# Expert weights split before the expert loop, all four pairs kept on chip, the loop unrolled

### What does this kernel compute?

```python
h = _rmsnorm(x, ln2_w)
probs = softmax(h @ router_w)
topv, topi = top_k(probs, 2)
weights = sum(one_hot(topi, 8) * (topv / sum(topv))[..., None], axis=-2)
gate = einsum('bsd,edm->bsem', h, w_gate)
up = einsum('bsd,edm->bsem', h, w_up)
act = silu(gate) * up * weights[..., None]
moe = einsum('bsem,emd->bsd', act, w_down)
return x + moe
```

### What does the change do?

The fetches of pairs 1, 2 and 3 move into self-attention, behind the fetch of pair 0, each still waiting for the split before it. The splits of pairs 1, 2 and 3 follow attention_out(2), z and attention_out(4) in POOL's order. The split tensors get four slots, so no split waits for a slot. The expert stage has no SP or POOL work on weights any more, and its loop is plain code of 56 units.

```diff
 # self_attention, SP
-            fetch_pair(sp, k, dram, 0)
+            for g in range(PAIRS):
+                fetch_pair(sp, k, dram, g)
 # self_attention, POOL
             attention_out(1)
-            split_pair(pool, k, 0, 0)
+            split_pair(pool, k, 0)
             attention_out(2)
+            split_pair(pool, k, 1)
             attention_out(3)
             z(range(TT))
-            for h in range(4, SA // HELD):
+            split_pair(pool, k, 2)
+            attention_out(4)
+            split_pair(pool, k, 3)
+            for h in range(5, SA // HELD):
                 attention_out(h)
 # fetch_pair
+    if g >= 1:
+        sp.wait_ge(k.split_s, g)
...
 # experts, SP and POOL
-            with sp.Fori(1, PAIRS) as g:
-                sp.wait_ge(k.split_s, g)
-                fetch_pair(sp, k, dram, g)
...
-        @block.gpsimd
-        def _(pool):
-            split_pair(pool, k, 1, 1)
-            with pool.Fori(1, PAIRS // 2) as g:
-                for slot in range(2):
-                    split_pair(pool, k, g * 2 + slot, slot, (down_ps, (g * 2 + slot - 1) * U))
 # experts, PE (ACT and DVE alike)
-            with pe.Fori(0, PAIRS // 2) as g:
...
-                for n in range(2 * U + 2):
-                    if n < 2 * U:
-                        if n % U == 0:
-                            pe.wait_ge(k.split_s, g * 2 + n // U + 1)
-                        gate_up(n)
-                    if n >= 2:
-                        down(n - 2)
+            for n in range(UNITS + 2):
+                if n < UNITS:
+                    gate_up(n)
+                if n >= 2:
+                    down(n - 2)
 # build
-        k.gu_hi, k.gu_lo = (sb(f"gu_{s}", [P, 2, 2, 2 * HID], F32R) for s in ("hi", "lo"))
-        k.dn_hi, k.dn_lo = (sb(f"dn_{s}", [P, 2, SLABS, D], F32R) for s in ("hi", "lo"))
+        k.gu_hi, k.gu_lo = (sb(f"gu_{s}", [P, PAIRS, 2, 2 * HID], F32R) for s in ("hi", "lo"))
+        k.dn_hi, k.dn_lo = (sb(f"dn_{s}", [P, PAIRS, SLABS, D], F32R) for s in ("hi", "lo"))
```

More of the change, by code:

```diff
@@ L1750, in fetch_pair, with split_pair @@
 def fetch_pair(sp, k, dram, g):
+    if g >= 1:
+        sp.wait_ge(k.split_s, g)
     for which, name in enumerate(("L0_ffn_w_gate", "L0_ffn_w_up")):
[L1753 to L1759, removed]
-    pool.wait_ge(k.raw_in, (g + 1) * 48)
[L1762 to L1767, removed]
+        sp.dma_start(k.gu_raw[:, which, :, :], dram[name][2 * g:2 * g + 2, :, :].rearrange("e d m -> d e m")).then_inc(k.raw_in, 16)
+    rows = dram["L0_ffn_w_down"][2 * g:2 * g + 2, :, :].rearrange("e m d -> (e m) d")
+    sp.dma_start(k.dn_raw[:, :, :], rows.rearrange("(s r) d -> r s d", r=P)).then_inc(k.raw_in, 16)
+def split_pair(pool, k, g):
+    pool.wait_ge(k.raw_in, (g + 1) * 48)
+    gu_raw = k.gu_raw[:, :, :, :].rearrange("p a e m -> p a (e m)")
+    pool.tensor_tensor(k.dn_hi[:, g, :, :], k.dn_raw[:, :, :], k.one[:, :].unsqueeze(2).broadcast_to([P, SLABS, D]), ALU.mult)
+    pool.tensor_scalar(k.gu_hi[:, g, :, :], gu_raw, 1.0, 1.0, ALU.mult, ALU.mult).then_inc(k.hi_made, 1)
     pool.wait_ge(k.hi_made, g + 1)
[L1769 to L1772, removed]
+    pool.tensor_tensor(k.gu_lo[:, g, :, :], gu_raw, f(k.gu_hi[:, g, :, :]), ALU.subtract)
+    pool.tensor_tensor(k.dn_lo[:, g, :, :], k.dn_raw[:, :, :], f(k.dn_hi[:, g, :, :]), ALU.subtract).then_inc(k.split_s, 1)
 def experts(nc, k, dram, out):
@@ L1803, in experts @@
         PARTS = (slice(0, SPLIT), slice(SPLIT, P))
+        UNITS = PAIRS * U
         def where(n):
@@ L1837, in weight_row, with gate_up, down @@
                 last.then_inc(w_ps, 1)
+            def gate_up(n):
+                g, c, s = where(n)
+                if n >= 3:
+                    pe.wait_ge(silu_s, n - 2)
+                    pe.wait_ge(weighed_s, n - 2)
+                for which, out in ((0, g_bank[n % 3]), (1, u_bank[n % 3])):
+                    for m, (w, x) in enumerate(((k.gu_hi, k.h2T_hi), (k.gu_hi, k.h2T_lo), (k.gu_lo, k.h2T_hi))):
+                        last = pe.matmul(out[:, :], w[:, g, which, s * P:(s + 1) * P],
+                                         x[:, c * BANK:(c + 1) * BANK], start=m == 0, stop=m == 2)
+                last.then_inc(gu_ps, 1)
+            def down(n):
+                g, c, s = where(n)
+                pe.wait_ge(a_lo_s, n + 1)
+                for m, (w, x) in enumerate(((k.dn_hi, act_hi), (k.dn_hi, act_lo), (k.dn_lo, act_hi))):
+                    last = pe.matmul(d_bank[c][:, :], w[:, g, s, :], x[:, n % 2, :], start=False, stop=False)
+                last.then_inc(down_ps, 1)
             pe.wait_ge(wcol_s, 1)
@@ L1880, in _, with mix, silu, head @@
         def _(act):
+            def mix(g, i):
+                act.activation(wide_mix[PARTS[i], g % 2, :], wide[PARTS[i], 2 * g + i, :], ACT.Copy).then_inc(mix_s, 1)
+            def silu(n):
+                act.wait_ge(gu_ps, n + 1)
+                if n >= 2:
+                    act.wait_ge(mul_s, n - 1)
+                act.activation(gate[:, n % 2, :], g_bank[n % 3][:, :], ACT.Silu).then_inc(silu_s, 1)
+            def head(n):
+                act.wait_ge(mul_s, n + 1)
+                if n >= 2:
+                    act.wait_ge(down_ps, n - 1)
+                act.activation(act_hi[:, n % 2, :], act_f[:, n % 2, :], ACT.Copy).then_inc(a_hi_s, 1)
             act.activation(warm[:, :], k.one[:, :], ACT.Silu)
@@ L1887, in _ @@
             act.wait_ge(w_s2, ROWS // 2)
[L1888 to L1912, removed]
+            for n in range(UNITS + 1):
+                if n >= 1:
+                    head(n - 1)
+                if n < UNITS:
+                    silu(n)
+                    if n % U < 2:
+                        mix(n // U, n % U)
             act.wait_ge(sum_ps, 1)
@@ L1919, in _, with weigh, product, tail @@
         def _(dve):
+            def weigh(n):
+                g, c, s = where(n)
+                dve.wait_ge(gu_ps, n + 1)
+                if n >= 2:
+                    dve.wait_ge(mul_s, n - 1)
+                if s == MIXED:
+                    dve.wait_ge(mix_s, g * 2 + 2)
+                    w = wide_mix[:, g % 2, c * BANK:(c + 1) * BANK]
+                else:
+                    w = wide[:, 2 * g + (s > MIXED), c * BANK:(c + 1) * BANK]
+                dve.tensor_tensor(up_w[:, n % 2, :], u_bank[n % 3][:, :], w, ALU.mult).then_inc(weighed_s, 1)
+            def product(n):
+                if n >= 2:
+                    dve.wait_ge(a_lo_s, n - 1)
+                dve.wait_ge(silu_s, n + 1)
+                dve.wait_ge(weighed_s, n + 1)
+                dve.tensor_tensor(act_f[:, n % 2, :], up_w[:, n % 2, :], gate[:, n % 2, :], ALU.mult).then_inc(mul_s, 1)
+            def tail(n):
+                dve.wait_ge(a_hi_s, n + 1)
+                dve.tensor_tensor(act_lo[:, n % 2, :], act_f[:, n % 2, :], f(act_hi[:, n % 2, :]), ALU.subtract).then_inc(a_lo_s, 1)
             dve.tensor_copy(wcol[:, :, :], k.weights[:, :, :].rearrange("p t e -> p e t")).then_inc(wcol_s, 1)
@@ L1926, in _ @@
             dve.wait_ge(w_s2, ROWS // 2)
[L1927 to L1959, removed]
+            for n in range(UNITS + 1):
+                if n < UNITS:
+                    weigh(n)
+                if n >= 1:
+                    tail(n - 1)
+                if n < UNITS:
+                    product(n)
             dve.wait_ge(sum_ps, 2)
```

### What did one profiled run look like?

How to read it: one execution, slowest core, us unless ns; L and a number is a source line. 1 busy time by engine, 2 the same in 40 slices (tenths; PEclk the granted TensorE clock), 3 DMA queues, 4 the chain that set the end, 5 groups by cost and what they waited for, 6 DMA issues and landing times. The chain is left out here.

```text
span 672.5 us, 11274 instructions
## 1 busy us (share of the span) xinstructions
PE 577.2 (86%) x3380; PEld 449.6 (67%) x3380; DVE 508.6 (76%) x1030; ACT 420.5 (63%) x1024; POOL 326.1 (48%) x606
## 2 busy tenths in 40 slices
PE   2959999999999889998886578999865896979996
PEld 1837778787777767776766456665545684857885
DVE  4657877878788687887796258989844799878994
ACT  2537877778767577786575248888833554544653
POOL 1345767767677656778586364554021506050000
PEclk9979999999999899999898759999985999887998
DMA  7020000001000000000000020000002200200001
GB/s 255 1 57 0 1 33 1 1 2 33 1 1 2 0 1 2 1 1 2 0 2 1 0 91 0 2 1 1 1 2 82 83 1 0 82 0 0 0 0 33
DMA packets 14391, 13.11 MB, mean 19 GB/s; under 512 B 2048, under 2 KB 13696, under 8 KB 14336
## 3 DMA queue, kind: packets, MB, share of 16 engines
q1 hardware_dynamic: 14032, 12.41, 5.8%
q10 hardware_dynamic: 304, 0.03, 0.0%
HBM read 11.92 MB, written 0.52 MB: 19 GB/s over the span
## 5 line engine op out<-in xcount | busy, mean ns | idle before, releaser
L1071 POOL TENSOR_SCALAR attn_probs<-attn_probs,rinv 128x512 f32<-128x512 f32 x128 | 87.4, 695 | 29.4 <-DVE rinv L975 29.4
L848 ACT ACTIVATE attn_probs<-bank,bias 128x512 f32<-128x512 f32 x128 | 87.4, 687 | 10.0 <-DVE bias L968 10.0
L984 DVE TENSOR_TENSOR pT_lo<-bank,pT_hi 128x512 fp32r<-128x512 f32 x128 | 87.3, 683 | 7.3 <-ACT pT_hi L864 5.8
L701 PE MATMUL bank<-ident,attn_probs 128*128 128x128 f32 x512 | 77.6, 285 | 12.4 <-POOL attn_probs L1071 11.8
L960 DVE TENSOR_REDUCE neg_max<-bank 128x1 f32<-128x512 f32 x128 | 81.9, 681 | 6.6 <-PE bank L686 6.6
L864 ACT ACTIVATE pT_hi<-bank 128x512 fp32r<-128x512 f32 x128 | 73.4, 595 | 15.3 <-PE bank L701 15.0
L701 PEld LDWEIGHTS bank<-ident,attn_probs 128*128 128x128 f32 x512 | 57.4, 143 | 36.4 <-POOL attn_probs L1071 21.0
L1904 ACT ACTIVATE act_hi<-act_f 128x512 fp32r<-128x512 f32 x56 | 35.4, 632 | 57.2 <-DVE act_f L1947 56.8
L731 PE MATMUL bank<-pT_hi,vals 128*128 128x256 f32 x256 | 67.7, 296 | 2.2 <-DVE pT_lo L984 1.4
L731 PE MATMUL bank<-pT_lo,vals 128*128 128x256 f32 x256 | 65.6, 288 | 0.0
L731 PEld LDWEIGHTS bank<-pT_hi,vals 128*128 128x128 f32 x256 | 49.9, 195 | 4.3 <-issue 1.7
(11 more groups left out here) (311 smaller groups left out, 1639.3 us busy)
## 6 DMA issues: line engine op xcount, KB each, us to landing
ctx_raw<-in_ctx SPq DMA_DIRECT2D x4, 512.0 KB, 5.0
wkv_raw<-in_L_xattn_Wkv SPq DMA_DIRECT2D x2, 1024.0 KB, 10.4
gu_raw<-in_L_ffn_w_gate SPq DMA_DIRECT2D x4, 448.0 KB, 3.6
gu_raw<-in_L_ffn_w_up SPq DMA_DIRECT2D x4, 448.0 KB, 4.3
dn_raw<-in_L_ffn_w_down SPq DMA_DIRECT2D x4, 448.0 KB, 5.3
x<-in_x SPq DMA_DIRECT2D x1, 512.0 KB, 6.8
wq_raw<-in_L_xattn_Wq SPq DMA_DIRECT2D x1, 512.0 KB, 10.3
wout_raw<-in_L_xattn_Wout SPq DMA_DIRECT2D x1, 512.0 KB, 11.9
```

Of the source, the lines that this page charges most:

```text
L701: last = pe.transpose(t_bank[half][:, j * N + t * P:j * N + (t + 1) * P], probs[:, g % 2, i, t, kt * P:(kt + 1) * P], k.ident[:, :])
L848: act.activation(probs[:, g % 2, i, t, :], score_bank(G, i)[:, :], ACT.Exp, bias=bias[:, t, h:h + 1], scale=X_SCALE, accum_out=row_sum[:, ...
L984: dve.tensor_tensor(pT_lo[:, i, 2 * half:2 * half + 2, :], t_bank[half][:, :].rearrange("p (j n) -> p j n", j=2), f(pT_hi[:, i, 2 * half:2 ...
L1071: pool.tensor_scalar(probs[:, g % 2, i, t, :], probs[:, g % 2, i, t, :], rinv[:, t, h:h + 1], 1.0, ALU.mult, ALU.mult).then_inc(p_norm_s, 1)
```

### What were the times without the change?

| | us |
|---|---|
| median of 3 runs (lowest to highest) | 672.4 (671.8 to 674.63) |
| span of the profiled execution | 672.5 |
| PE busy | 577.2 (86%) |
| DVE busy | 508.6 (76%) |
| ACT busy | 420.5 (63%) |
| POOL busy | 326.1 (48%) |
| mean granted TensorE clock | 0.938 of full speed |

### Did it help?

Change in run time: -3.0%.

| | before | after |
|---|---|---|
| median, us (lowest to highest) | 672.1 (668.35 to 674.63) | 651.01 (649.93 to 651.96) |
| ratio, 95% interval | | 0.9703 (0.9662 to 0.9744) |
| span of the profiled execution, us | 672.5 | 649.9 |
| unit loop, first gate matmul to end of the last down, us | 138.2 | 117.7 |

The changed kernel is 21 us faster. The unit loop runs from 526.10 to 664.26 in the trace of before and from 525.56 to 643.21 in that of after: 20.5 us of the 22.6 us between the two spans lie in it; 19.3 of them come after the first down matmuls. The forecast of 654 us, 650 to 660, holds.

What follows compares the result with a forecast made beforehand. The prediction took PE to set the expert loop's pace: 672.5 us, less 20 us of lost PE time, plus 0.5 us in self-attention, gave 653 us; a little POOL slip made it 654 us, range 650 to 660.

Steps and rivals of the forecast that it cites:

- PE bounds the loop, and what it loses can be counted from the chain: Expert loop: PE sets the pace at 0.68 us per three matmuls; 110.2 us of work took 132.3, 22.1 us lost.
- the last drain: End of the expert loop: 5.8 us for 12 matmuls worth 2.7 us, so 3.1 us of loss stays.
- 19 us of lost PE time: Expert loop from the first down matmuls: 22.1 us lost, of which all but the last drain's 3.1 us goes.
- 1 us from its start: Start of the expert loop: about 1 us more goes, where POOL's split of pair 1 stretches an act_lo.
- Three losses, two collisions and a drain: Expert loop: twice POOL's split stretches DVE's act_f from 0.7 to up to 4.5 us; between the halves the pipeline drains.
- The half clock behind the gaps: Expert loop: after each gap PE runs at half clock, 1.28 us for three matmuls.
- The price in self-attention, 0.5 us: End of self-attention: three added splits make DVE's last sums wait for POOL, about 0.4 us, entered as 0.5 us.
- all further slip comes on top: Self-attention: whatever POOL slips beyond the forecast chain adds to the roughly 0.4 us wait of DVE's last sums.
- No contention in self-attention: Self-attention: DVE reads mostly PSUM, its sums 11.6 us apart with or without a split, so splits should not hold it up.
- the strongest way to be slower: Self-attention: three splits lock DVE out, some 11 us each, giving 685 us; slower overall was given 0.02.
- the 658 us for splits that run as long as in the loop: Self-attention: if splits take 11 us there, as in the loop, instead of 9.5, the kernel takes 658 us.
- slip of POOL: Self-attention: a little slip of POOL's chain raises the forecast from 653 to 654 us.

### Why was the prediction right?

The kernel went from 672.1 to 651.0 us mainly because POOL no longer reads SBUF while the expert loop's DVE operations with two SBUF inputs run. Putting POOL operations of the forms of a split back into the changed kernel's loop, with nobody waiting for their results, gave 668.8 us. Memsets of about the same POOL time gave 649.9 us, and the fetches put back gave 650.9 us. The smaller cause is that the loop's pipeline no longer empties in the middle; both put back together gave 669.3 us.

**PE bounds the loop, and what it loses can be counted from the chain: right, with a slip in the last drain.** The forecast took 19 us of lost PE time out of the loop and 1 us from its start. The loop fell from 138.2 to 117.7 us, by 20.5: 19.3 us behind the first down matmuls and 1.2 us before them. The forecast left 3.1 us to the last drain, as 5.8 us for 12 matmuls. It holds 15, worth 3.4 us: six of gate and up and nine of down. So only 2.4 us stay there, and the same count gives 19.7 us. The forecast of this term was 0.3 us from the measured 19.3 by way of a miscount of 0.7.

**Three losses, two collisions and a drain: right in kind, but they are no sum.** A collision is a split of POOL that meets DVE's operations in the loop, the drain the emptying of the pipeline between the loop's halves. The changed kernel with the pipeline emptied in the middle of its loop took 654.4 us, so the moved splits are worth 16.3 us beside the 670.7 us of before in that comparison, and the drain about 3.4 us. Taking only the drain away, by writing the loop out with the splits in place, gave 2.0 us. In the loop's chain the drain alone costs 4.7 us, the collisions alone 17.9 us, both 18.7 us. Where the second collision falls on the refilling pipeline, PE can't lose the same time twice, and with both put back the drain had no half clock of its own behind it. The forecast's total was safe from this, since it counted PE's lost time as a whole. The 5 us expected of the written-out loop were off by 3 us: they added up one gap by itself, and took its 3.4 us for empty, though six down matmuls ran in it and PE was idle for 1.7 us.

**The half clock behind the gaps: right for the three gaps that cost the time, but not for each gap.** With the pipeline emptied in the middle of the loop, three matmuls took 1.53 and 1.28 us behind the gap instead of 0.68. In the kernel before, PE was idle for 1.53 us until 564.45 and the clock stayed full (busy time of PE, PEld, DVE, ACT and POOL, then the clock, DMA share, GB/s):

```profile
564.00:566.00 2.00, 1.55 (x7) 1.29 (x8) 2.00 (x2) 0.00 (x0) 2.00 (x1) 1.00 0.00 0
```

It was at half only after the next idle time, of 4.57 us. Behind the drains, with idle times of 0.7 and 1.0 us, it fell in some traces and not in others. What PE did before matters: 32 transposes without use in the 6 us in which PE waited for the routing brought the transposes behind it, which spread the routing weights, from 0.50 to 1.00 of the clock, and the kernel from 651.0 to 647.5 us.

**The price in self-attention, 0.5 us: it was nothing, by 0.2 us.** POOL's chain was forecast to release the buffer of DVE's last sums of the attention output at 494.9 us and did at 494.1. The forecast had put 7 us for the last fetch, where its own figure was 6.5 and the trace has 6.3, and POOL ran 0.2 us ahead; DVE's last sums wanted their buffer at 494.35 us. That the price was nothing and not 0.5 us hangs on less than 1 us, which is luck as much as forecast. That all further slip comes on top was right: 3.97 us of more POOL work made these sums wait 3.85 us longer and cost 4.9 us in the median.

**No contention in self-attention: right.** The two-input DVE operation there takes one input from PSUM and kept 0.69 us beside POOL's 4.01 us subtraction. So the strongest way to be slower, splits that hold DVE up in self-attention and cost 33 us there (685 us), did not happen. Nor did the 658 us for splits that run as long as in the loop: they took 9.5 us each.

**Measured 3 us below the 654 us.** The sum stood at 653; 1 us had been added for slip of POOL that did not come. The last 2 us are of the size of the scatter: of the profiled pair, 1.5 us are the 16 matmuls at the very end that add the layer's input, at half clock (3.35 us) before and at full clock (1.80 us) after, and with the memsets they ran at half clock again, in a kernel of the same time. What decides the clock behind that last drain was not settled.

### What carries over to other kernels?

- Count PE's lost time over the whole stretch, not gap by gap: gaps that touch overlap, and removing one of them alone gives less than its length. Here the drain was worth 4.7 us of the loop alone and 0.8 to 1.7 us on top of the collisions. And look at the engine's own timeline before you call a gap in the chain of waits empty: the chain shows only what released the next step.
- Before giving POOL work beside a busy DVE, list DVE's operations with both inputs in SBUF. Put POOL's reading work where DVE reads PSUM; if it can't move, cut it into pieces (671.5 to 663.2 us here with nothing else changed), or let POOL only write.
- Where PE waits for another engine before a dense stretch, matmuls without use in the idle time can pay (3.6 us here by the medians). Independent matmuls belong in a drain, not in the PE-bound loop before it (2.6 us against none).

### What did the runs show of the hardware?

- A DVE operation held up by POOL counts as busy: act_f, the product of the up and gate parts, stands in the rows with 4.51 us where it works 0.69 us, so DVE's busy share hid the wait. It ended 0.5 to 0.6 us after the POOL operation that it had met.
- POOL is held up too: its operations took 2.11, 2.13, 4.33 and 2.52 us beside such DVE operations, and 1.68, 1.69, 4.01 and 2.07 us in self-attention.
- In pieces POOL's split took 20.2 us beside DVE instead of 11, and 13.0 us in self-attention instead of 9.5, and was still the cheaper way.
- The half clock did not follow the length of a single idle time: in the kernel before, 1.53 us of idle PE left the clock at 1.00, and 0.72 and 1.01 us at the loop's turn were followed by 0.50 from 596 to 599 us.
